# Gate weights of a mixture-of-experts layer applied on ScalarE, three chunks summed on GpSimd, transposes in place of diagonal matmuls

## The chip, the cores and the metric

One core of one Trainium2 chip runs the whole kernel. The metric is device microseconds of one execution; three runs of the kernel before gave a median of 283.02 us (281.72 to 285.43). The profile is of one further execution that took 280.89 us.

## What is computed

An activation x (4 batches of 256 tokens, 256 channels) passes four residual layers, each fed with a layernorm: a selective state-space layer (conv, silu, a scan over 256 tokens with 16 states per channel), a mixture of eight experts with the best two of eight gates, an attention whose weights come from a second input, and a low-rank layer with eight softmax gates. The second layer is the one changed:

```python
logits = x @ router_w + router_b
topk_vals, topk_idx = top_k(logits, 2)
full_w = sum(one_hot(topk_idx, 8) * softmax(topk_vals)[..., None])
h = einsum('td,edf->etf', xf, expert_w) + expert_b
combined = einsum('etf,te->tf', silu(h), full_w)
out = combined @ proj_w + proj_b
y = x + out;  y = norm_w * y / sqrt(mean(y*y) + eps)
```

## The kernel before, in words

All data stay in SBUF in float32. The scan layer works by batch b (0 to 3), everything behind it by unit j (0 to 7; two halves of 128 tokens per batch). Each engine walks one list of pieces; the table WHEN (lines 60 to 141) gives each piece its slots in that list, one per batch or unit, so the order on each engine is written out by hand, and `at(piece, k)` asks whether the present slot is that piece. Engines meet only by semaphores, and an engine that waits holds up all that stands behind in its list.

**The scan**, 16 times per batch (n): ScalarE makes exp(delta*A) in one of two PSUM banks (`dA`, L597 to L601), GpSimd multiplies du by the broadcast row B (`dBu`, L458), VectorE runs the scan (L783) and multiplies by the row C (`g`, L796), and TensorE adds the transposed product to the bank yT (`gT`, L989: four float32 transposes, accumulating in PSUM). After n = 15 VectorE gates the sum (L803) and GpSimd adds x (L467); the units 2b and 2b+1 can then begin.

**A unit**: normalise (`xn1`), transpose (`xn1T`), split into two float32r parts (`xh` on ScalarE L613, `xl` on VectorE L818), six small matmuls for the eight gates (`logit`), then four chunks of two experts (`expert`, L1014 to L1033: seven matmuls of 512 columns into one of the two banks hE). Chunk c may start when the product of chunk c-2 has been taken out of its bank (L1027). For each chunk ScalarE takes tanh(h/2) (`silu`, L603 to L607) and VectorE makes (1 + tanh) * h (`eg`, L713). Beside that VectorE finds the two best gates (L822 to L833), ScalarE their exponential (L617) and GpSimd the eight weights of each token, `whalf` (`gden`, L482 to L493). GpSimd then writes eight 128x128 diagonal matrices of these weights, `wdiag` (L500). TensorE multiplies each expert's product with its diagonal (`combT`, L1035 to L1049: four matmuls per chunk, 16 per unit, all into one bank): this weighs, sums and transposes at once. Behind it come `proj`, the norms and the layers three and four (`xn2T`, `xm`, `xn3T`, `h1`, `lg2`, `vx`, `avxT`, `o`), which end in `xout` and a store.

TensorE's matmuls all go through the helper in L908; in the trace a float32 matmul shows as two records and a float32 transpose as one. All transfers are issued from SyncE in the order of its list: the rows of B and C by quarter of a batch (`BC`), the store and reload of `BC_rows`, and `eb_rows`, the experts' biases, which wait for a split on VectorE (`split_small`).

Of the kernel before, what the change touches and what calls it, by code (L numbers as in the profile page):

```python
# [32 lines left out]
P = 128  # L33
B, L, D, C = 4, 256, 256, 128
H = D // P
# [30 lines left out]
    "pool": {  # L66
        "g_rstd": ((0, 9, 30, 46),), "du": ((1, 18, 42, 75),),
        "dBu": ((2, 20, 47, 77), (3, 21, 48, 79), (4, 23, 49, 83), (5, 24, 54, 85), (6, 26, 56, 89), (7, 28, 57, 90),
# [14 lines left out]
        "q": ((26, 56, 101, 129),), "aexp": ((29, 61, 114, 134),), "att": ((32, 65, 117, 147),),  # L83
        "attT": ((34, 67, 121, 164),), "xh": ((41, 64, 83, 107, 137, 158, 173, 183),),
        "silu": ((45, 70, 89, 119, 146, 160, 174, 191), (51, 74, 95, 123, 148, 163, 177, 192), (52, 78, 99, 126, 153,
            167, 180, 193), (57, 79, 104, 128, 156, 169, 182, 195)), "gexp": ((48, 73, 98, 127, 150, 162, 175, 190),),
        "combT": ((62, 90, 112, 142, 168, 176, 185, 198),), "yss": ((66, 93, 120, 145, 171, 179, 188, 200),),
        "xn2T": ((76, 103, 133, 154, 178, 186, 196, 205),), "xn3T": ((92, 122, 141, 165, 184, 194, 202, 207),),
        "h1": ((94, 125, 143, 170, 187, 199, 204, 209),), "alpha": ((108, 131, 149, 172, 189, 201, 206, 210),),
        "avxT": ((115, 135, 155, 181, 197, 203, 208, 211),),  # L90
# [1058 lines left out]
```

## Time and profile before

| | |
|---|---|
| median of three runs | 283.02 us |
| the profiled execution | 280.89 us |
| its span, first to last instruction | 279.1 us |
| last scan output summed on TensorE (last `gT`) | 213.15 us after the span's start |
| busy share of the span: PE, DVE, ACT, POOL | 86%, 80%, 54%, 55% |

The span is what the trace covers; 1.8 us of the execution lie around it. PE is TensorE's matmuls, DVE VectorE, ACT ScalarE, POOL GpSimd and SP SyncE. A row of a timeline gives the start in us from the span's start, the duration, the engine, the line, the operation, what it writes and reads, the count, and in brackets the idle time of its engine ahead of it with what ended it. The duration of pipelined instructions overlaps the next one's; the distance of two starts is what one costs.

### The profile page before, as it was taken

The page shows a single profiled execution, that of the slowest core. Times are in us where ns is not written, and L with a number is a line of the kernel's source. Part 1 is how long each engine was busy: PE and PEld are TensorE (multiplying, and loading weights), DVE is VectorE, ACT ScalarE, POOL GpSimd, SP SyncE. Part 2 cuts the span into 40 slices and gives each one's busy share as a digit, 9 for nine tenths or more (in the row PEclk, how much of TensorE's full clock was granted, in tenths as well). Part 3 has the DMA queues.
Part 4 walks back from the last instruction along what each step waited for, and adds up shares of the span by engine and source line. Part 5 has one row for each costly group of instructions (what it writes and reads, how often), then busy time and mean ns, then how long its engine had stood idle before and what let it go on. Part 6 is the DMA issues. An engine that isn't in the chain of part 4 may idle for free.

```text
span 279.1 us, 4324 instructions
## 1 busy us (share of the span) xinstructions
PE 238.9 (86%) x1324; PEld 193.7 (69%) x1324; DVE 223.0 (80%) x472; ACT 149.4 (54%) x414; POOL 152.5 (55%) x183
## 2 busy tenths in 40 slices
PE   7574846639789889699899999999999999999894
PEld 5453534428567868478779787996988889797752
DVE  2198898699999989999999999998987555743622
ACT  2256568664677885438578857475345142232230
POOL 3015567475769676838687669467862182340100
PEclk9965885776999999979999999999999999999999
DMA  7839239303198000029500050000000000000001
GB/s 263 369 124 382 94 119 354 137 0 113 39 255 353 2 4 0 0 67 312 230 0 2 1 152 19 20 0 4 0 19 4 1 0 21 0 0 21 19 0 39
DMA packets 7526, 24.70 MB, mean 89 GB/s; under 512 B 1224, under 2 KB 2896, under 8 KB 7120
## 3 DMA queue, kind: packets, MB, share of 16 engines
q1 hardware_dynamic: 7504, 24.44, 24.8%
q8 instruction: 10, 0.16, 0.2%
q14 instruction: 12, 0.10, 0.1%
HBM read 23.24 MB, written 1.18 MB: 88 GB/s over the span
## 4 chain that ended last, share of the span: by engine, by line
PE 33%; DVE 13%; issue 4%; ACT 2%; POOL 0%; POOLq 0%; DVEq 0%; ACTq 0%
PE hE L908 10%; PE pB L908 6%; DVE dA L783 5%; PE pA L908 5%; PE pP L908 5%; PE dA L908 4%; PE yT L989 2%; DVE hC L796 2%; DVE ew_raw L713 1%; PE pB L996 1%; DVE ew_raw L890 1%; PE dA L996 1%; PE pA L996 1%; DVE gap L828 0%; ACT L559 0%
## 5 line engine op out<-in xcount | busy, mean ns | idle before, releaser
L458 POOL TENSOR_TENSOR dBu<-du,Brep 128x512 f32<-128x512 f32 x64 | 84.2, 1323 | 31.2 <-DVE dA L783 29.3
L783 DVE TENSOR_TENSOR_SCAN dA<-dA,dBu 128x512 f32<-128x512 f32 x64 | 77.4, 1219 | 2.8 <-ACT dA L599 2.6
L599 ACT ACTIVATE dA<-delta,negA_n 128x256 f32<-128x256 f32 (+1 forms) x128 | 55.1, 463 | 0.0
L989 PE MATMUL yT<-early_sb,hC 128*128 128x128 f32 x256 | 41.7, 301 | 5.5 <-DVE hC L796 5.2
L796 DVE TENSOR_TENSOR hC<-dA,Crep 128x512 f32<-128x512 f32 x64 | 42.8, 680 | 1.8 <-PE yT L989 1.4
L989 PEld LDWEIGHTS yT<-early_sb,hC 128*128 128x128 f32 x256 | 33.4, 155 | 13.5 <-DVE hC L796 9.9
L597 ACT ACTIVATE dA<-zero 128x1 f32<-128x1 f32 x64 | 10.9, 170 | 38.0 <-DVE hC L796 38.0
L908 PE MATMUL hE<-ew_hi,xh 128*128 128x512 f32 x64 | 27.4, 428 | 0.6 <-DVE logit L822 0.5
L607 ACT ACTIVATE ew_raw<-hE 128x512 f32<-128x512 f32 x32 | 19.0, 592 | 15.5 <-PE hE L908 15.5
L713 DVE SCALAR_TENSOR_TENSOR ew_raw<-ew_raw,hE 128x512 f32<-128x512 f32 x32 | 21.5, 677 | 5.7 <-ACT ew_raw L607 5.6
L908 PE MATMUL hE<-ew_lo,xh 128*128 128x512 f32 x64 | 25.3, 395 | 0.0
L908 PE MATMUL hE<-ew_hi,xl 128*128 128x512 f32 x64 | 25.2, 394 | 0.0
L908 PE MATMUL pA<-ew_raw 128*128 128x128 f32 x192 | 23.8, 275 | 0.0
L908 PEld LDWEIGHTS pA<-ew_raw 128*128 128x128 f32 x192 | 22.8, 192 | 0.2
L908 PE MATMUL pP<-ctx,early_sb 128*128 128x256 f32 x64 | 17.5, 434 | 5.4 <-DVE gate L755 3.8
L908 PEld LDWEIGHTS pP<-ctx,early_sb 128*128 128x128 f32 x64 | 13.9, 224 | 8.5 <-DVE gate L755 4.2
L500 POOL TENSOR_TENSOR ew_raw<-early_sb,whalf 128x1024 f32<-128x1024 f32 x8 | 15.3, 1907 | 0.2
L908 PEld LDWEIGHTS hE<-ew_hi,xh 128*128 128x128 f32 x64 | 12.1, 189 | 4.1 <-DVE ew_raw L713 1.7
L434 POOL TENSOR_TENSOR brstd<-bve,neg_half 128x1 f32<-128x1 f32 x8 | 4.5, 557 | 18.4 <-DVE bve L705 18.4
L908 PEld LDWEIGHTS hE<-ew_lo,xh 128*128 128x128 f32 x64 | 12.0, 188 | 2.9
L908 PEld LDWEIGHTS hE<-ew_hi,xl 128*128 128x128 f32 x64 | 12.1, 189 | 1.8
L908 PE MATMUL hE<-eb_rows,ones2r 128*128 128x512 f32 x32 | 12.6, 395 | 0.0
(179 smaller groups left out, 469.1 us busy)
## 6 DMA issues: line engine op xcount, KB each, us to landing
Brep<-BC_rows SPq DMA_DIRECT2D x16, 512.0 KB, 7.5
Crep<-BC_rows SPq DMA_DIRECT2D x16, 512.0 KB, 8.3
ew_raw<-experts SPq DMA_DIRECT2D x1, 2048.0 KB, 10.4
late_sb<-late SPq DMA_DIRECT2D x1, 1950.0 KB, 10.2
xin<-x SPq DMA_DIRECT2D x1, 1024.0 KB, 12.4
out<-xout SPq DMA_DIRECT2D x8, 128.0 KB, 1.9
early_sb<-early SPq DMA_DIRECT2D x1, 763.0 KB, 4.6
ctx<-ctxT SPq DMA_DIRECT2D x1, 512.0 KB, 6.8
```

The costliest lines, as they stand in the source:

```text
L434: nc.gpsimd.tensor_tensor(dst, src, neg_half[:, 0:src.shape[-1]], ALU.pow).then_inc(done.sem, 1)
L458: nc.gpsimd.tensor_tensor(dBu[:, n % 2], du[:, b % 2], rows(Brep, b, n).unsqueeze(1).to_broadcast([P, H, L]), ALU.mult).then_inc(dBu_done. ...
L500: nc.gpsimd.tensor_tensor(wdiag[:, :, :], ident.unsqueeze(1).to_broadcast([P, E, P]), whalf[:, j % 2, :].unsqueeze(2).to_broadcast([P, E, ...
L597: fn(dA[n % 2][:, L:L + 1], zero[:, :], ACT.Copy)
L599: i = fn(halves(dA[n % 2][:, :])[:, h, h:], delta[:, b % 2, h, h:], ACT.Exp, scale=negA_n[:, h * DS + n:h * DS + n + 1])
L607: fn(eth[:, c], hE[(c + 1) % 2][:, :], ACT.Tanh, scale=0.5).then_inc(eth_done.sem, 1)
L713: v.scalar_tensor_tensor(eg[:, c], eth[:, c], 1.0, hE[(c + 1) % 2][:, :], ALU.add, ALU.mult).then_inc(eg_done.sem, 1)
L783: v.tensor_tensor_scan(out=dA[n % 2][:, :], data0=dA[n % 2][:, :], data1=dBu[:, n % 2].rearrange("p h l -> p (h l)"), initial=0.0, op0=ALU ...
L796: v.tensor_tensor(hC[:, n % 2], halves(dA[n % 2][:, :]), rows(Crep, b, n).unsqueeze(1).to_broadcast([P, H, L]), ALU.mult).then_inc(g_done. ...
L908: return nc.tensor.matmul(out_, lhsT, rhs, start=first, stop=last, **kw)
L989: i = nc.tensor.matmul(halves(yT[:, :])[:, k, h * P:(h + 1) * P], hC[:, n % 2, h, k * P:(k + 1) * P], ident, is_transpose=True, start=Fals ...
L996: last = nc.tensor.transpose(dst[:, h * P:(h + 1) * P], src[:, h * P:(h + 1) * P], ident)
```

## The change

Two more ScalarE instructions per chunk multiply (1 + tanh) by the token's weight, as weight * tanh + weight, for each of the chunk's two experts. VectorE's instruction becomes a plain product. GpSimd no longer writes diagonals; it adds the products of the chunks 0, 1 and 2 into `esum`. TensorE transposes the two halves of `esum` and of chunk 3, two experts each, into the bank, accumulating. The table WHEN is new for every engine. SyncE's transfers of B and C have semaphores for even and odd batches, and `m_mv` waits for the `xn1` of the unit before.

```diff
     "sp": {
-        "BC": ((2, 8, 14, 19), (4, 9, 15, 20), (6, 11, 16, 21), (7, 13, 18, 23)), "late": ((3,),),
-        "eb_rows": ((10,),), "store": ((22, 24, 25, 26, 27, 28, 29, 30),),
+        "BC": ((2, 8, 14, 19), (4, 9, 15, 20), (6, 10, 16, 21), (7, 11, 17, 23)), "late": ((3,),),
+        "eb_rows": ((12,),), "store": ((22, 24, 25, 26, 27, 28, 29, 30),),
...
     "pool": {
-        "wdiag": ((36, 53, 70, 88, 101, 110, 117, 125),), "yrms": ((45, 65, 81, 97, 112, 118, 123, 129),),
+        "esum": ((38, 56, 76, 90, 107, 117, 127, 133), (40, 60, 77, 92, 108, 118, 128, 135)),
...
     "dve": {
-        "u": ((0, 24, 73, 139),), "experts_hi": ((1,), (2,), (3,), (6,), (9,), (10,), (14,), (27,)),
-        "experts_lo": ((4,), (5,), (7,), (12,), (15,), (19,), (42,), (69,)), "g_stats": ((8, 17, 79, 115),),
+        "experts_hi": ((0,), (1,), (3,), (5,), (8,), (11,), (12,), (15,)), "u": ((2, 29, 84, 141),),
+        "experts_lo": ((4,), (6,), (9,), (13,), (14,), (16,), (17,), (18,)), "g_stats": ((7, 21, 46, 131),),
...
-        "eg": ((84, 122, 174, 224, 273, 310, 340, 383), (97, 136, 175, 231, 282, 313, 345, 384), (98, 146, 191, 244,
-            292, 319, 347, 386), (103, 150, 193, 250, 296, 324, 351, 390)),
+        "eg": ((91, 132, 188, 231, 276, 317, 352, 386), (96, 137, 193, 238, 281, 322, 358, 387), (101, 147, 197, 242,
+            288, 330, 360, 388), (105, 154, 201, 250, 294, 334, 361, 390)),
...
     "pe": {
-            167), (22, 56, 111, 175), (23, 59, 113, 177), (25, 63, 117, 180), (26, 65, 118, 181), (27, 66, 120, 184)),
-        "q": ((16, 45, 98, 125),), "en": ((20, 49, 109, 133),), "attT": ((24, 61, 122, 178),),
-        "xn1T": ((34, 57, 81, 105, 140, 166, 190, 204),),
-        "expert": ((37, 62, 86, 115, 144, 172, 194, 215), (40, 67, 87, 119, 155, 173, 195, 216), (43, 68, 96, 127,
-            156, 174, 196, 217), (48, 73, 97, 128, 157, 179, 199, 218)),
-        "logit": ((38, 60, 85, 114, 145, 171, 193, 214),),
-        "combT": ((50, 77, 106, 138, 165, 186, 202, 219), (51, 78, 107, 141, 168, 187, 203, 223), (52, 79, 108, 147,
-            169, 189, 205, 224), (54, 80, 112, 149, 170, 191, 207, 225)),
-        "proj": ((58, 90, 116, 151, 183, 198, 210, 230),), "xn2T": ((69, 100, 131, 159, 197, 209, 222, 236),),
-        "xm": ((71, 102, 135, 163, 200, 211, 229, 237),), "xn3T": ((89, 124, 148, 176, 206, 221, 232, 240),),
+            (22, 52, 100, 157), (23, 58, 106, 164), (24, 61, 107, 165), (25, 62, 113, 169), (27, 64, 114, 170)),
+        "q": ((18, 48, 94, 131),), "en": ((21, 55, 101, 140),), "attT": ((26, 63, 119, 175),),
+        "xn1T": ((31, 54, 80, 108, 136, 156, 179, 193),), "logit": ((34, 57, 83, 111, 139, 160, 182, 197),),
+        "expert": ((35, 59, 84, 112, 142, 161, 183, 201), (40, 60, 86, 116, 143, 167, 185, 202), (43, 68, 96, 123,
+            148, 172, 187, 205), (47, 69, 98, 127, 149, 173, 188, 206)),
+        "combT": ((50, 78, 104, 132, 158, 177, 191, 209), (53, 79, 105, 134, 159, 178, 192, 212)),
+        "proj": ((56, 81, 109, 137, 163, 181, 196, 214),), "xn2T": ((70, 99, 126, 151, 180, 189, 210, 220),),
...
@@ gpsimd @@
-                    nc.gpsimd.tensor_tensor(wdiag[:, :, :], ident.unsqueeze(1).to_broadcast([P, E, P]),
-                                            whalf[:, j % 2, :].unsqueeze(2).to_broadcast([P, E, P]), ALU.mult).then_inc(wdiag_done.sem, 1)
+                for c in range(1, CHUNKS - 1):
+                    if (j := at("esum", c - 1)) is None:
+                        continue
+                    wait(pool, eg_done, j, c + 1)
+                    if c == 1:
+                        wait(pool, combT_mm, j - 1)
+                        nc.gpsimd.tensor_tensor(esum, eg[:, 0], eg[:, 1], ALU.add).then_inc(esum_done.sem, 1)
+                    else:
+                        wait(pool, esum_done, j, c - 1)
+                        nc.gpsimd.tensor_tensor(esum, esum, eg[:, c], ALU.add).then_inc(esum_done.sem, 1)
@@ scalar, silu_part @@
                     wait(act, combT_mm, j - 1)
+                    wait(act, esum_done, j - 1)
                     fn(eth[:, c], hE[(c + 1) % 2][:, :], ACT.Tanh, scale=0.5).then_inc(eth_done.sem, 1)
+                    wait(act, eth_done, j, 2 * c + 1)
+                    wait(act, whalf_done, j)
+                    for k in range(2):
+                        w = whalf[:, j % 2, 2 * c + k:2 * c + k + 1]
+                        i = fn(eth[:, c, k * D:(k + 1) * D], eth[:, c, k * D:(k + 1) * D], ACT.Identity, scale=w, bias=w)
+                    i.then_inc(eth_done.sem, 1)
@@ vector, weighted_silu @@
-                wait(dve, eth_done, j, c + 1)
-                v.scalar_tensor_tensor(eg[:, c], eth[:, c], 1.0, hE[(c + 1) % 2][:, :], ALU.add, ALU.mult).then_inc(eg_done.sem, 1)
+                wait(dve, eth_done, j, 2 * c + 2)
+                v.tensor_tensor(eg[:, c], hE[(c + 1) % 2][:, :], eth[:, c], ALU.mult).then_inc(eg_done.sem, 1)
@@ tensor @@
-                for c in range(CHUNKS):
+                for c, part in enumerate((esum, eg[:, CHUNKS - 1])):
...
                     for k in range(2):
                         for h in range(H):
-                            i = mm(bank_a(j)[:, h * P:(h + 1) * P], eg[:, c, k * D + h * P:k * D + (h + 1) * P], wdiag[:, 2 * c + k],
+                            i = nc.tensor.matmul(bank_a(j)[:, h * P:(h + 1) * P], part[:, k * D + h * P:k * D + (h + 1) * P], ident, is_transpose=True,
```

In the new lists the pieces on TensorE between unit 6's `logit` (182) and its third `expert` (187) are `expert` 183, `xm` of unit 4 (184), `expert` 185 and `avxT` of unit 3 (186); the pieces between unit 7's last `expert` (206) and its `proj` (214) are `h1` of unit 5, `o` of unit 4, `combT`, `xn2T` of unit 6, `lg2` of unit 5, `combT` and `xm` of unit 6. Moved behind the last `gT` (slot 184 before, 170 now) are `h1` of unit 3 (182 before, 171 now), `attT` of batch 3 and the chunks 2 and 3 of unit 5's `expert`; moved ahead of unit 7's last `expert` are `avxT` of unit 4 and `xn3T` of unit 5. On VectorE the last `g` has slot 318 before and 315 now, and the pieces that pass from ahead of it to behind it are two of unit 5's four `eg` and the small `arec` of batch 3; none passes the other way.

## Rows read from the trace of the kernel before

**Rows 1.** Page, busy time by engine: us, share of the span, instructions.

```profile
PE 238.9 (86%) x1324; PEld 193.7 (69%) x1324; DVE 223.0 (80%) x472; ACT 149.4 (54%) x414; POOL 152.5 (55%) x183
```

**Rows 2.** Windows, busy us by engine in five stretches, then granted clock, DMA share, GB/s.

```profile
60.00:120.00 60.00, 49.32 (x273) 39.86 (x274) 58.45 (x107) 38.87 (x106) 43.69 (x47) 0.93 0.27 89
120.00:183.00 63.00, 61.66 (x390) 52.41 (x389) 62.41 (x129) 42.84 (x126) 45.07 (x51) 0.98 0.28 89
183.00:213.40 30.40, 30.24 (x188) 25.69 (x187) 26.23 (x60) 16.29 (x48) 19.16 (x26) 1.00 0.02 6
213.40:258.00 44.60, 44.58 (x265) 37.23 (x264) 24.91 (x85) 13.46 (x40) 16.16 (x28) 1.00 0.02 7
258.00:279.10 21.10, 15.93 (x79) 11.13 (x78) 7.96 (x26) 5.02 (x15) 1.65 (x3) 1.00 0.06 19
```

**Rows 3.** Waits of VectorE from 183 to 213.4: us in total, times, longest.

```profile
DVE dA L783 <- ACT dA L599: 1.3, 1, 1.3
DVE ew_raw L713 <- ACT ew_raw L607: 1.0, 3, 0.4
DVE ew_raw L890 <- PE pB L908: 0.7, 1, 0.7
DVE logit L822 <- PE hE L908: 0.5, 1, 0.5
```

**Rows 4.** Timeline of ScalarE, the transfer of batch 3's attention out of PSUM.

```profile
208.65 0.60 ACT L585 ACTIVATE attT<-pP 128x512 f32<-128x512 f32 x1 [2.56 <-PE pP L914]
```

**Rows 5.** Groups by line and form: busy us, mean ns of one, idle before.

```profile
L908 PE MATMUL pA<-ew_raw 128*128 128x128 f32 x192 | 23.8, 275 | 0.0
L908 PE MATMUL pP<-ew_raw 128*128 128x128 f32 x64 | 8.0, 276 | 0.0
L989 PE MATMUL yT<-early_sb,hC 128*128 128x128 f32 x256 | 41.7, 301 | 5.5 <-DVE hC L796 5.2
L607 ACT ACTIVATE ew_raw<-hE 128x512 f32<-128x512 f32 x32 | 19.0, 592 | 15.5 <-PE hE L908 15.5
L580 ACT ACTIVATE aexp<-aexp,arec 128x256 f32<-128x256 f32 x8 | 3.6, 503 | 0.3 <-DVE arec L776 0.3
L713 DVE SCALAR_TENSOR_TENSOR ew_raw<-ew_raw,hE 128x512 f32<-128x512 f32 x32 | 21.5, 677 | 5.7 <-ACT ew_raw L607 5.6
L796 DVE TENSOR_TENSOR hC<-dA,Crep 128x512 f32<-128x512 f32 x64 | 42.8, 680 | 1.8 <-PE yT L989 1.4
L500 POOL TENSOR_TENSOR ew_raw<-early_sb,whalf 128x1024 f32<-128x1024 f32 x8 | 15.3, 1907 | 0.2
L467 POOL TENSOR_TENSOR x<-y,xin 128x512 f32<-128x512 f32 x4 | 5.1, 1274 | 8.3 <-DVE y L803 8.3
L597 ACT ACTIVATE dA<-zero 128x1 f32<-128x1 f32 x64 | 10.9, 170 | 38.0 <-DVE hC L796 38.0
```

**Rows 6.** Timeline of TensorE: last `gT`, then unit 7's experts, `combT`, `avxT` and `proj`.

```profile
212.72 0.60 PE L989 MATMUL yT<-early_sb,hC 128*128 128x128 f32 x4
...
240.35 0.47 PE L908 MATMUL hE<-ew_hi,xh 128*128 128x512 f32 x1
...
246.99 1.05 PE L908 MATMUL pP<-ew_raw 128*128 128x128 f32 x8
247.88 0.60 PE L996 MATMUL pB<-early_sb,ew_raw 128*128 128x128 f32 x4
248.32 0.38 PE L996 MATMUL dA<-early_sb,xn 128*128 128x128 f32 x2
...
255.37 1.03 PE L908 MATMUL pP<-late_sb,combT 128*128 128x256 f32 x4
```

**Rows 7.** Timeline of VectorE, unit 7's gate logits read from the bank.

```profile
240.53 0.17 DVE L822 TENSOR_TENSOR logit<-hE,late_sb 128x8 f32<-128x8 f32 x1 [0.52 <-PE hE L908]
```

**Rows 8.** Timeline of GpSimd, unit 7's eight weights written.

```profile
243.79 0.20 POOL L493 TENSOR_TENSOR whalf<-pick 128x8 f32<-128x8 f32 x1
```

**Rows 9.** Waits of SyncE's queue: us in total, times, longest.

```profile
SPq L410 <- DVE eb_lo L696: 22.0, 1, 22.0
```

More of the change, by code:

```diff
@@ L83 @@
[L83 to L87, printed above, removed]
@@ L88 @@
[L88 to L90 removed]
+        "uth": ((0, 11, 40, 76),), "dtBC": ((1, 14, 44, 82),), "sp_pos": ((2, 19, 52, 85),),
+        "sp_abs": ((3, 16, 48, 86),), "sp_exp": ((4, 22, 60, 87),), "sp_log": ((5, 27, 63, 93),),
+        "zth": ((6, 21, 54, 96),),
[3 rows of a table added]
@@ new lines @@
+        "q": ((25, 58, 105, 136),), "aexp": ((30, 65, 116, 163),), "att": ((32, 69, 120, 168),),
+        "attT": ((34, 71, 131, 171),), "xh": ((39, 62, 89, 114, 139, 156, 173, 184),),
+        "gexp": ((42, 68, 95, 118, 142, 161, 176, 189),),
+        "silu": ((45, 73, 100, 122, 144, 162, 178, 191), (49, 74, 103, 125, 146, 166, 179, 192), (53, 78, 106, 127,
+            150, 169, 181, 195), (56, 81, 109, 133, 152, 170, 182, 196)),
+        "combT": ((61, 88, 112, 138, 157, 172, 185, 199),), "yss": ((67, 92, 115, 140, 165, 177, 187, 201),),
@@ L91 @@
+        "xn2T": ((79, 108, 130, 151, 175, 183, 198, 205),), "xn3T": ((97, 121, 145, 164, 186, 193, 202, 207),),
+        "h1": ((99, 123, 149, 167, 188, 197, 204, 209),), "alpha": ((102, 128, 153, 174, 190, 200, 206, 210),),
+        "avxT": ((110, 134, 159, 180, 194, 203, 208, 211),),
     },
     "dve": {
-        "u": ((0, 24, 73, 139),), "experts_hi": ((1,), (2,), (3,), (6,), (9,), (10,), (14,), (27,)),
-        "experts_lo": ((4,), (5,), (7,), (12,), (15,), (19,), (42,), (69,)), "g_stats": ((8, 17, 79, 115),),
@@ L95 @@
-        "zn": ((11, 35, 90, 138),), "delta": ((13, 50, 109, 200),), "gate": ((16, 40, 94, 179),),
-        "scan": ((18, 60, 126, 216), (21, 63, 137, 219), (22, 67, 140, 235), (26, 72, 151, 243), (29, 75, 155, 251),
[6 rows of a table removed]
-            121, 215, 318)), "amax": ((48, 104, 205, 245),), "arec": ((55, 111, 210, 263),), "split_small": ((58,),),
-        "gated": ((61, 133, 217, 320),), "m_stats": ((64, 70, 143, 149, 222, 266, 325, 334),),
-        "m_mv": ((66, 83, 145, 159, 225, 267, 326, 349),), "m_ve": ((68, 89, 147, 172, 227, 281, 327, 350),),
@@ new lines @@
+        "experts_lo": ((4,), (6,), (9,), (13,), (14,), (16,), (17,), (18,)), "g_stats": ((7, 21, 46, 131),),
+        "zn": ((10, 36, 69, 167),), "delta": ((19, 54, 114, 191),), "gate": ((20, 43, 102, 180),),
+        "scan": ((22, 61, 126, 224), (24, 64, 136, 227), (26, 65, 140, 235), (27, 75, 143, 241), (31, 78, 149, 245),
[6 rows of a table added]
+            125, 217, 315)), "amax": ((51, 115, 211, 310),), "arec": ((57, 119, 218, 320),),
+        "gated": ((62, 128, 226, 319),), "m_stats": ((66, 74, 134, 145, 232, 264, 325, 332),),
@@ L205, in build @@
         eg = eth
-        wdiag = ew_raw[:, 2048:3072].rearrange("p (e c) -> p e c", e=E)
+        esum = ew_raw[:, 2048:2560]
         avx = ew_raw[:, 3072:3584].rearrange("p (k r) -> p k r", k=K)
@@ L345, in build @@
         BC_out = sig("BC_out", 16)
-        B_in, C_in = ([sig("%s_in%d" % (n, k), 16) for k in range(B_PARTS)] for n in "BC")
+        B_in, C_in = ([[sig("%s_in%d%s" % (n, k, odd), 16) for k in range(B_PARTS)] for odd in ("_even", "_odd")] for n in "BC")
         dt_mm, sp_abs_done, sp_exp_done, sp_log_done = sig("dt_mm"), sig("sp_abs_done"), sig("sp_exp_done"), sig("sp_log_done")
@@ L808, in slot @@
                 if (j := at("m_mv")) is not None:
+                    wait(dve, xn1_done, j - 1)
                     aggregate(mmv, mst, m_stats, m_mv, j)
@@ L1038, in slot @@
                     if c == 0:
-                        wait(pe, wdiag_done, j)
+                        wait(pe, esum_done, j)
                         wait(pe, x3_done, j - 1 if j <= FREED else j - 2)
```

65 lines of the change are left out of this document (30 added, 35 removed), and 41 rows, old and new, of the table WHEN.

## The prediction

> **What bounds the kernel now.** I read the busy shares first [rows 1]: TensorE 86%, VectorE 80%, so neither alone explains the time. The reader then needs the table by stretches [rows 2], which shows two regimes. From 60 to 183 us VectorE is busy 58.45 of 60 and 62.41 of 63 us: it carries the scans, and TensorE, though nearly as busy, is waited for little. From 213.4 to 258 us TensorE is busy 44.58 of 44.60 us and VectorE little more than half: the scans are over and the last units queue for TensorE. Between the two, from 183 to 213.4, TensorE is full (30.24 of 30.40) and VectorE is not (26.23, so 4.2 idle); what VectorE waits for there is TensorE itself, or ScalarE [rows 3]. The largest of these, 1.3 us for `dA`, is again TensorE's lateness: ScalarE stood 2.56 us in front of batch 3's `attT` until TensorE delivered it, and the next `dA` was queued behind [rows 4]. The last 21 us are the last unit's chain.
>
> So I cut the span at the end of the last `gT`, called G: it starts at 212.72, four transposes cost 0.43 to 0.44, so G = 213.15 [rows 6]. Ahead of G VectorE sets the pace, behind it TensorE. The span is 279.1, so 65.95 us lie behind G.
>
> **Part 1, diagonals become transposes (TensorE).** `combT` shows 192 + 64 = 256 records, 32 per unit, two for each of 16 float32 matmuls; the accumulating transposes of `gT` show 256 records for 256 transposes [rows 5]. Price them by starts, not by durations, which overlap: eight `combT` records go from 246.99 to 247.88, 0.89 us; four transposes from 247.88 to 248.32, 0.44 [rows 6]. A unit pays 4 x 0.89 = 3.56 before and 8 x 0.11 = 0.88 after, so 2.68 less, 21.4 over eight units. The new transposes have the form of `gT`, so the price is a measured one. (The Trainium skill, "TensorE: Matmul & The Clock Gate", section Terms, calls transpose mode four times faster for FP32; the rows show half a matmul's cost, not a quarter. By the page a unit would save another 0.43 us; the rows decide.)
>
> How much of the 21.4 counts? Ahead of G, where five units' `combT` lie, TensorE's saving helps only as far as VectorE waits for it. Behind G three units' `combT` lie in either order: 12 x 0.89 = 10.7 goes, 6 x 0.44 = 2.6 comes. But the new lists push work over the line: `h1` of unit 3 (eight records of 128 columns, 0.89 like a `combT` chunk), batch 3's `attT` (four transposes, 0.44) and two expert chunks (28 matmuls from 240.35 to 246.99, so 1.66 a chunk [rows 6]): 4.65 comes back. Net behind G: -8.0 + 4.65 = -3.4 us.
>
> It comes off in one place. Unit 7's last expert ends at 246.99 and its `proj` starts at 255.37, 8.4 us later [rows 6]. Between them the new list has 2.68 less `combT`, and `avxT` (0.44) and `xn3T` (0.22) now stand earlier: -3.3, so `proj` would start 5.0 us after the last expert. Is its input there? Behind the last expert come tanh 0.59, two weightings 0.9, the product 0.69: 2.2 us with hand-offs not counted; GpSimd's second sum, fed 1.66 earlier, ends at about 1.8. The transposes stand some 2.6 us behind the last expert in the list (`h1` 0.89, and `o`, eight records of 256 columns, 1.76), so yes. From `proj` on the chain is the one of before, 23.7 us. Between G and the last expert the work is the same, 33.8 us.
>
> **Part 2, the weighting on ScalarE.** 64 instructions of 128x256 with scale and bias both from a column. No row has that form. The nearest has a scale from a column (L580), 503 ns; below, two halves can't cost less than one tanh of 512 columns, 592 ns, so 296 each; so 64 x 0.296 = 19 to 64 x 0.503 = 32 us. I take 0.45 each, nearer to L580 because that is the same function on the same shape, a little less for the overlap within a pair: 28.8 us, 0.9 per chunk [rows 5]. (The Trainium skill, "ScalarE: Activation LUTs", section What ACT_TABLE_LOAD costs, gives an ACTIVATE 186 ns plus 0.833 per column, about 93 more for each column operand, and an overlap of about 93 back to back. An estimate by that page is 492 ns each, 31.5 us, 0.98 per chunk; that would move the sum ahead of G by some tenths. It speaks against the change, not enough to turn it.)
>
> Ahead of the last `dA` lie 20 of the 32 chunks (units 0 to 4), so 18.0 us more ScalarE: 38.87 + 42.84 + 16.29 = 98.0 busy of 153.4 becomes 116, 76% [rows 2]. What hides it is ScalarE's idle time in front of `dA`, 38.0 us of waiting for VectorE's `hC` [rows 5]. Where that cover is missing, a `dA` stands 0.9 us later and a scan waits. Bounds: 0, all hidden; 20 x 0.9 = 18.0, nothing hidden. I take 1.3, one such stall as rows 3 and 4 show when ScalarE was held up, since three quarters load leaves room and a `dA` is normally one scan early.
>
> **Part 3, the new wait for `whalf`.** The weighting of chunk 0 now needs the token weights, which before only the diagonals needed. From unit 7's logits at 240.53 to `whalf`, 243.79 + 0.20, is 3.5 us [rows 7, 8]. Queued behind the waiting ScalarE are the other chunks, and behind chunk 0's product is expert chunk 2, which needs the bank. From logits to a free bank: 3.5 + 0.9 + 0.69 and some 0.3 of hand-offs = 5.4. In unit 6 TensorE has two chunks, `xm` (four records of 256 columns, 0.87 at twice the price of 128) and `avxT` to do meanwhile: 3.3 + 0.87 + 0.44 = 4.6, so it stands 0.8. In unit 7 `h1`, `vx` and `lg2` lie in between too, no stall. Ahead of G it falls into VectorE's regime, at nothing unless ScalarE holds a `dA` behind it; that is the slow rival.
>
> **Part 4, GpSimd and VectorE.** Eight `wdiag` of 1.907 (15.3) go, sixteen sums of 1.274 (20.4, by L467, the same shape) come: 5.1 us more on an engine busy 55% [rows 1, 5]. What hides it is its waiting for VectorE; uncovered it would cost 0.64 per unit. VectorE's product stays: 677 ns before, 680 for a plain product with one operand in PSUM (L796) [rows 5]. But two `eg` move from ahead of the last `g` to behind it: 2 x 0.60 plus a small one = -1.3 ahead of G (starts again: an instruction of 0.68 hands on after 0.60). The splits of the expert weights all move ahead of the first scan, the same work, where VectorE otherwise waits; nothing, between -1 and +1.
>
> **Part 5, transfers and order.** SyncE stood 22.0 us in front of `eb_rows` [rows 9]; two quarters of batch 1 now go out before it. No row shows a wait for those two quarters, so 0. `eb_rows` itself now comes with unit 0 and may delay its first expert by up to 1 us, in VectorE's regime: 0. The wait of `m_mv` is on VectorE's own earlier work: 0.
>
> **The sum.** Ahead of G: -1.3 (Part 4), and of the 4.2 idle from 183 to 213.4 I take back 3.4, since by then TensorE has 13.4 us less to do (five units) and 4.65 put off, and the waits there come down to TensorE's lateness [rows 3, 4]; plus 1.3 (Part 2). G moves by -3.4 to 209.7. Behind G: -3.3 + 0.8 = -2.5, and I take -2.6 with hand-offs that the fewer waits of `combT` drop. Span 279.1 - 6.0 = 273.1; with the 1.8 around it 274.9. The profiled run took 280.89 against a median of 283.02, a factor 1.0076: 277.0 us, 2.1% faster. A measurement of this kernel can tell about 2% from no change, 5.7 us, so the forecast lies just on that border.
>
> **The rivals.**
> *The gate on ScalarE* (slower). With tanh, two weightings and the wait for `whalf` in one slot, ScalarE comes late to `dA` and every scan behind it slips. For: VectorE has no slack from 60 to 183 [rows 2], and a held ScalarE did cost a scan [rows 3, 4]. Against: 38.0 us of ScalarE's time before `dA` is waiting [rows 5]. Without it G would be 213.15 - 1.3 - 3.4 = 208.45; 63.35 lie behind. It is slower by 2% from a span of 284.7, so from 12.9 us of stalls, 0.65 per chunk of the 0.9 added. At 0.75 per chunk: 208.45 + 15.0 + 63.35 = 286.8, a time of 291.
> *TensorE's saving falls into VectorE's shadow* (no change that can be told). The idle of 183 to 213.4 turns out to be order, not TensorE; it stays and small stalls of 2 come: G = 213.8, span 277.2, time 281. For: VectorE's work ahead of G is the same but for 1.3. Against: rows 3 and 4 name TensorE.
> *Everything comes off.* No stall on ScalarE, all 4.2 back and another 3 from VectorE's small gaps: G = 204.7, span 268, time 272. Against: VectorE is 98% busy from 60 to 183, so little more can be there.
> That the change would not do what it says is hardly a rival: 128 fewer float32 matmuls on TensorE are certain.
>
> **How the numbers follow.** Forecast case (273.5 to 279.5): 0.48, of it 0.28 under 277.4, which is 2% faster, and 0.20 above. Shadow (279.5 to 288.7): 0.21. Everything: 0.18. ScalarE's gate: 0.13. Faster 0.28 + 0.18 = 0.46, same 0.20 + 0.21 = 0.41, slower 0.13. The range goes from 270.5, about the bound where all idle is gone, to 287, where some 60% of ScalarE's added time would show. The forecast's own range is 273.5 to 279.5.
>
> **What would show it.** Right: `combT` 64 records of 0.11; TensorE no longer full before G and VectorE still above 95% from 60 to 183; G near 210; `proj` of unit 7 some 5 us behind its last expert; 23.7 us from there. Wrong: VectorE's waits for `dA` above 5 us, a ScalarE that sits in front of the weighting waiting for GpSimd, experts waiting for `eg`, or G later than 213.

## The result, and the profile after

The changed kernel takes 269.74 us (median; 269.21 to 271.21) against 283.21 (281.72 to 285.43): a ratio of 0.9526, interval 0.9453 to 0.96. The forecast was 277.0, with 270.5 as the lower end of its range. Its profiled execution took 269.21 us, its span is 267.4. Some executions of a kernel fall in a slower state; the medians and ratios here and below are of the others.

The page of the changed kernel, busy time by engine, then the chain that ended last by engine:

```profile
PE 219.3 (82%) x1132; PEld 169.2 (63%) x1132; DVE 223.5 (84%) x472; ACT 181.5 (68%) x478; POOL 156.9 (59%) x191
...
DVE 35%; PE 19%; issue 16%; ACT 13%; POOL 2%; DVEq 0%; POOLq 0%; ACTq 0%
```

Against [rows 1] TensorE has 19.6 us less, ScalarE 32.1 more, VectorE the same 223. The chain, with PE at 33% and DVE at 13% before, now runs mostly on VectorE.

Windows of the changed kernel, columns as in [rows 2]: the same stretches, then the whole stretch from the first scan to the start of batch 3's gated output (`gated`, VectorE's first piece behind the scans).

```profile
60.00:120.00 60.00, 48.40 (x257) 36.99 (x255) 58.02 (x105) 45.85 (x122) 44.27 (x50) 0.95 0.19 72
120.00:183.00 63.00, 57.74 (x336) 46.48 (x335) 62.97 (x136) 52.76 (x145) 50.95 (x60) 1.00 0.23 73
183.00:213.40 30.40, 28.18 (x161) 22.35 (x160) 27.20 (x62) 22.52 (x63) 18.05 (x23) 1.00 0.02 5
213.40:258.00 44.60, 41.95 (x217) 32.30 (x217) 25.78 (x84) 23.99 (x60) 15.72 (x28) 1.00 0.03 10
...
25.95:202.86 176.91, 145.96 (x788) 113.82 (x787) 173.28 (x325) 137.49 (x375) 129.00 (x142) 0.93 0.27 94
```

TensorE is no longer full anywhere [rows 2]. The last line is the one to read. Its counterpart in the kernel before, windows again, the second and third line for later use:

```profile
26.75:213.35 186.60, 161.95 (x933) 133.34 (x931) 176.17 (x330) 119.69 (x338) 127.38 (x138) 0.93 0.26 88
...
120.00:127.00 7.00, 7.00 (x48) 5.98 (x46) 6.97 (x17) 2.96 (x11) 3.23 (x3) 0.85 0.45 106
127.00:134.00 7.00, 7.00 (x43) 5.94 (x43) 7.00 (x11) 5.89 (x18) 5.79 (x6) 1.00 1.00 356
```

Batch 3's gated output starts at 202.86, not 213.35: 10.5 us earlier. The first scan starts 0.8 earlier (it wanders between 25.95 and 27.94 from run to run of this order), VectorE's work in the stretch is 2.9 shorter (176.17 to 173.28; a sum of unlike things, see the last section), and the time in which VectorE is not busy there falls from 10.43 to 3.63, 6.8 us. Call this last number the gap; it is the measure in all that follows.

Timeline of TensorE, changed kernel: the last `gT`, the last expert's last matmul, unit 7's transposes into `combT` and its `proj`.

```profile
201.57 1.03 PE L999 MATMUL yT<-early_sb,hC 128*128 128x128 f32 x8
...
238.63 0.40 PE L918 MATMUL hE<-eb_rows,ones2r 128*128 128x512 f32 x1
238.87 1.05 PE L918 MATMUL dA<-xn3T,late_sb 128*128 128x128 f32 x8
...
241.49 0.60 PE L1057 MATMUL pP<-early_sb,ew_raw 128*128 128x128 f32 x4
...
242.51 0.63 PE L1057 MATMUL pP<-early_sb,ew_raw 128*128 128x128 f32 x4
...
243.84 1.03 PE L918 MATMUL pP<-late_sb,combT 128*128 128x256 f32 x4
```

Eight records from 201.57 cost 0.87, so G = 202.44, 10.7 earlier than before [rows 6]. `proj` starts 243.84 - 238.87 = 5.0 us behind the last expert (8.4 before), and from there to the end it is 23.6. But the last expert ends 36.4 behind G, against 33.8. So 64.96 us lie behind G, 1.0 less than before.

Groups of the changed kernel by line and form:

```profile
L615 ACT ACTIVATE ew_raw<-ew_raw,whalf 128x256 f32<-128x256 f32 x64 | 35.0, 594 | 4.8 <-POOL whalf L493 3.8
L722 DVE TENSOR_TENSOR ew_raw<-hE,ew_raw 128x512 f32<-128x512 f32 x32 | 21.7, 679 | 7.6 <-ACT ew_raw L615 7.4
L599 ACT ACTIVATE dA<-zero 128x1 f32<-128x1 f32 x64 | 10.5, 164 | 22.4 <-DVE hC L805 22.1
L500 POOL TENSOR_TENSOR ew_raw<-ew_raw 128x512 f32<-128x512 f32 x8 | 10.4, 1305 | 3.1 <-DVE ew_raw L722 3.1
L1057 PE MATMUL pA<-early_sb,ew_raw 128*128 128x128 f32 x48 | 6.9, 278 | 1.3 <-POOL ew_raw L503 0.8 <-DVE x L877 0.3
```

The transposes replaced the matmuls with diagonals at the price of `gT`. ScalarE's waiting for `hC` in front of `dA` went from 38.0 [rows 5] to 22.1: these 15.9 us take up half of ScalarE's 32.1 us of new work.

### The profile page after: what moved, and what is told of

Read it like the earlier page. It is cut to its first block, busy times and chain, and to the rows that moved or that the text cites. A ratio compares the mean times of both kernels' runs of the same rounds, so it can differ in the third digit from the quotient of the medians.

```text
span 267.4 us, 4055 instructions
## 1 busy us (share of the span) xinstructions
PE 219.3 (82%) x1132; PEld 169.2 (63%) x1132; DVE 223.5 (84%) x472; ACT 181.5 (68%) x478; POOL 156.9 (59%) x191
## 4 chain that ended last, share of the span: by engine, by line
DVE 35%; PE 19%; issue 16%; ACT 13%; POOL 2%; DVEq 0%; POOLq 0%; ACTq 0%
DVE dA L792 11%; DVE hC L805 7%; PE hE L918 5%; PE dA L918 4%; ACT dA L601 4%; DVE ew_raw L722 3%; ACT ew_raw L615 3%; PE pB L918 3%; PE pP L918 2%; DVE xn L718 2%; ACT ew_raw L610 2%; PE yT L999 1%; ACT L601 1%; ACT L561 1%; DVE ew_raw L900 1%
## 5 line engine op out<-in xcount | busy, mean ns | idle before, releaser
L458 POOL TENSOR_TENSOR dBu<-du,Brep 128x512 f32<-128x512 f32 x64 | 82.7, 1300 | 30.4 <-DVE dA L792 28.0
L999 PE MATMUL yT<-early_sb,hC 128*128 128x128 f32 x256 | 41.2, 295 | 13.3 <-DVE hC L805 13.1
L999 PEld LDWEIGHTS yT<-early_sb,hC 128*128 128x128 f32 x256 | 31.6, 151 | 22.2 <-DVE hC L805 18.7
L615 ACT ACTIVATE ew_raw<-ew_raw,whalf 128x256 f32<-128x256 f32 x64 | 35.0, 594 | 4.8 <-POOL whalf L493 3.8
L918 PE MATMUL hE<-ew_hi,xh 128*128 128x512 f32 x64 | 28.3, 442 | 4.4 <-DVE ew_raw L722 4.1
L722 DVE TENSOR_TENSOR ew_raw<-hE,ew_raw 128x512 f32<-128x512 f32 x32 | 21.7, 679 | 7.6 <-ACT ew_raw L615 7.4
L599 ACT ACTIVATE dA<-zero 128x1 f32<-128x1 f32 x64 | 10.5, 164 | 22.4 <-DVE hC L805 22.1
L918 PE MATMUL pP<-ctx,early_sb 128*128 128x256 f32 x64 | 16.7, 420 | 3.9 <-DVE gate L764 2.4
L918 PEld LDWEIGHTS pP<-ctx,early_sb 128*128 128x128 f32 x64 | 13.2, 213 | 6.7 <-DVE gate L764 2.7
L500 POOL TENSOR_TENSOR ew_raw<-ew_raw 128x512 f32<-128x512 f32 x8 | 10.4, 1305 | 3.1 <-DVE ew_raw L722 3.1
L503 POOL TENSOR_TENSOR ew_raw<-ew_raw 128x512 f32<-128x512 f32 x8 | 10.3, 1284 | 3.3 <-DVE ew_raw L722 3.1
L434 POOL TENSOR_TENSOR grstd<-gve,neg_half 128x2 f32<-128x2 f32 x4 | 3.3, 824 | 13.9 <-DVE gve L734 13.9
```

The costliest lines, as they stand in the source:

```text
L458: nc.gpsimd.tensor_tensor(dBu[:, n % 2], du[:, b % 2], rows(Brep, b, n).unsqueeze(1).to_broadcast([P, H, L]), ALU.mult).then_inc(dBu_done. ...
L500: nc.gpsimd.tensor_tensor(esum, eg[:, 0], eg[:, 1], ALU.add).then_inc(esum_done.sem, 1)
L503: nc.gpsimd.tensor_tensor(esum, esum, eg[:, c], ALU.add).then_inc(esum_done.sem, 1)
L599: fn(dA[n % 2][:, L:L + 1], zero[:, :], ACT.Copy)
L615: i = fn(eth[:, c, k * D:(k + 1) * D], eth[:, c, k * D:(k + 1) * D], ACT.Identity, scale=w, bias=w)
L722: v.tensor_tensor(eg[:, c], hE[(c + 1) % 2][:, :], eth[:, c], ALU.mult).then_inc(eg_done.sem, 1)
```

## The experiments

Ratios are to the kernel before, measured beside each run (its median there lay between 281.7 and 283.2 us), with their 95% intervals; the changed kernel stands at 0.9526.

**Order alone: `diag_neworder`.** The changed kernel's lists with the arithmetic of before (diagonals on GpSimd, sixteen matmuls, no weighting on ScalarE).

```diff
-                    wait(act, whalf_done, j)
...
-                v.tensor_tensor(eg[:, c], hE[(c + 1) % 2][:, :], eth[:, c], ALU.mult).then_inc(eg_done.sem, 1)
+                v.scalar_tensor_tensor(eg[:, c], eth[:, c], 1.0, hE[(c + 1) % 2][:, :], ALU.add, ALU.mult).then_inc(eg_done.sem, 1)
...
+                                i = mm(bank_a(j)[:, h * P:(h + 1) * P], eg[:, c, k * D + h * P:k * D + (h + 1) * P], wdiag[:, 2 * c + k],
```

> The old arithmetic (diagonals written on GpSimd, 16 float32 matmuls per unit, no weighting on ScalarE) in the new order of every engine; three chunks' diagonal matmuls at the first combT slot, the fourth at the second. Theory (two causes: the new order gains some 4 us in batch 0, where no changed instruction runs, and TensorE's saving gains the rest): a span of 275 to 280, ratio 0.98 to 1.0. Rival, the order alone did it: 266 to 271, ratio about 0.955. Rival, TensorE's saving alone: 279 or more, and batch 0's gated output at 66 to 67 us as before.

Measured: 286.17 us, 1.0116 [1.0032, 1.02]. Windows, first scan to batch 3's gated output:

```profile
27.65:213.82 186.17, 158.54 (x906) 127.72 (x905) 172.85 (x325) 117.05 (x333) 125.90 (x137) 0.93 0.25 89
```

The work of VectorE is as short as in the changed kernel, but the gap is 13.3. The new order by itself is worth nothing; it is slightly worse. Waits of VectorE, 26 to 214:

```profile
DVE xl L818 <- ACT xh L612: 5.1, 3, 2.3
DVE dA L782 <- ACT dA L598: 4.5, 3, 2.5
DVE logit L822 <- PE hE L908: 2.2, 1, 2.2
```

They return below, nearly the same, when only TensorE is made heavy again.

**TensorE's saving alone: `before_pe_light`.** The kernel before, old lists, with a light `combT`: eight transposes a unit, as in the changed kernel. It leaves out the weighting and the second expert of each chunk; GpSimd still writes the diagonals.

```diff
-                    for k in range(2):
-                        for h in range(H):
-                            i = mm(bank_a(j)[:, h * P:(h + 1) * P], eg[:, c, k * D + h * P:k * D + (h + 1) * P], wdiag[:, 2 * c + k],
...
+                    for h in range(H):
+                        i = nc.tensor.matmul(bank_a(j)[:, h * P:(h + 1) * P], eg[:, c, h * P:(h + 1) * P], ident, is_transpose=True,
...
```

> The kernel before in its old order, with combT alone made light: per chunk two transposes of the first expert's half in place of four float32 matmuls with diagonals, so eight transposes per unit as in the changed kernel; GpSimd still writes the diagonals, ScalarE and VectorE do what they did. It leaves out the weighting and the second expert of each chunk. TensorE has 21.4 us less to do. Theory A, TensorE's time counts by itself because it and VectorE both sit on the path ahead of G: 270 to 273 us, G 9 to 11 us earlier than in the kernel before. Theory B, the old order can't use it and the new order is needed: 276 to 279, G at most 4 earlier (with what lies behind G shorter by some 8 us less what the old order holds). The step of the prediction (ahead of G only VectorE's visible idle comes back): the same as theory B ahead of G.

Measured: 283.73 us, 1.0055 [1.0001, 1.0109]. 21.4 us less on TensorE, and no gain at all: theory A falls, and B promised too much. Windows of this kernel:

```profile
27.81:218.13 190.32, 156.78 (x813) 124.21 (x811) 175.74 (x330) 119.78 (x338) 127.02 (x138) 0.89 0.25 86
...
120.00:127.00 7.00, 3.80 (x20) 2.04 (x20) 7.00 (x15) 2.16 (x7) 2.09 (x4) 0.98 0.14 43
127.00:134.00 7.00, 6.84 (x23) 5.48 (x24) 5.26 (x11) 4.02 (x13) 4.85 (x5) 0.50 0.99 315
...
213.40:240.00 26.60, 23.09 (x124) 18.03 (x124) 17.36 (x51) 9.77 (x28) 11.47 (x18) 0.99 0.02 6
```

The gap is 14.6, larger than the 10.4 of before. Two things go with the lost saving. From 120 to 127 TensorE, lighter now, is busy 3.80 of 7 us (7.00 before), and in the next 7 us its granted clock is 0.50, the lower of its two levels, 1.2 GHz (1.00, 2.4 GHz, before); VectorE then stands too (busy 5.26 of 7). And behind the scans TensorE, full before, waits for VectorE's pieces. Its waits from 213 to 260:

```profile
PE hE L996 <- DVE xn L709: 2.1, 2, 1.8
PE pB L996 <- DVE xn L709: 1.1, 1, 1.1
PE pP L1045 <- DVE ew_raw L713: 0.6, 1, 0.6
```

That fits lists which bring these norms when a heavy TensorE wanted them. From batch 3's gated output to the end it is 65.4 us, against 65.75 before.

**TensorE's saving taken back: `pe_filled`.** The changed kernel with twelve float32 matmuls of the identity ahead of each unit's first transposes, 2.66 us a unit, 21 in all.

```diff
                     if c == 0:
+                        for _ in range(12):
+                            mm(bank_a(j)[:, D:D + P], ident, ident, True, True)
```

> The changed kernel with 12 float32 matmuls of the identity per unit ahead of its transposes, into columns of the bank that proj overwrites: 24 records of 0.11 us, 2.66 us a unit, just what the transposes saved on TensorE, 21 us in all. Theory (TensorE's saving is worth 6 to 8 us): 6 to 9 us longer than the changed kernel, most of it behind the last gT. Rival (TensorE was not the bound, the order did it): under 3 us longer. Rival (TensorE is the bound throughout): 15 to 21 us longer.

Measured: 289.5 us, 1.021 [1.0089, 1.0332], 20 us over the changed kernel, for 21 us of TensorE. My theory until then, that most of the gain ahead of G came from the order and TensorE counted only behind, fell with it.

**Where TensorE counts: `pe_filled_early`, `pe_filled_late`, `pe_filled_early_half`.** The same filler in units 0 to 4 only (below), in units 5 to 7 only, and with six matmuls in units 0 to 4.

```diff
-                        for _ in range(12):
+                        for _ in range(12 if j < 5 else 0):
```

> The changed kernel with twelve float32 matmuls of the identity added behind combT in units 0 to 4 only, 13.3 us more on TensorE, all ahead of G. If TensorE's time ahead of G counts for what it is: G later by 9 to 12 us, time 279 to 282. If VectorE sets the pace ahead of G and TensorE has room there, as the prediction's step had it: G later by at most 4, time at most 274.

> The changed kernel with the same twelve matmuls in units 5 to 7 only, 8.0 us more on TensorE, all behind G. Both views put TensorE on the path there: time 276 to 278, G where it was. The two fillers should add up to the 20 us that the filler in all units cost; if they add to much less, the loss comes only when the delay of the early units meets the late ones.

> The changed kernel with six float32 matmuls of the identity (1.33 us) in place of twelve in units 0 to 4: 6.7 us more on TensorE ahead of G. Twelve cost 10.8 us. If each us on TensorE counts alike: 275 us. If TensorE has a slack of some 4 us ahead of G that has to be used up first (7 us of transposes, 4.4 of them ahead of G, moved G by 0.5 only): 271 to 273.

Measured: 280.53 (0.9939 [0.9904, 0.9974]), 277.18 (0.9792 [0.9699, 0.9885]) and 273.88 us (0.9719 [0.9638, 0.98]). Late, 8.0 us of TensorE cost 7.4. Early, 13.3 cost 10.8, 6.7 cost 4.1. Early and late together make 18.2 of the 19.8 that the filler in all units cost. First scan to batch 3's gated output, windows, first of the early filler, then of its half:

```profile
26.07:214.13 188.06, 162.42 (x906) 130.07 (x905) 174.03 (x324) 137.39 (x375) 129.09 (x142) 0.92 0.25 88
```

```profile
27.36:207.52 180.16, 155.68 (x847) 124.03 (x846) 172.80 (x325) 137.43 (x375) 128.00 (x142) 0.91 0.26 92
```

Against 176.91 the stretch grows by 11.2 with twelve and 3.3 with six, so the second six cost 7.9 for 6.7 and the first six half of theirs. By these traces the new order has some 3 to 4 us of room on TensorE ahead of G, and beyond it each microsecond counts. How TensorE's lateness reaches VectorE is in the waits of VectorE in the early filler, 26 to 214:

```profile
DVE xl L828 <- ACT xh L622: 6.1, 3, 2.3
DVE dA L792 <- ACT dA L601: 4.4, 3, 2.5
DVE logit L832 <- PE hE L918: 2.2, 1, 2.2
```

In the changed kernel the same view, 26 to 202, has 2.2 for `dA` and 0.6 for the bank yT, and nothing above 1.2 at a time. The releaser named is ScalarE for the most part, but only TensorE was touched.

**The weighting: `no_weight`.** The changed kernel without the two weightings and without the wait for `whalf`; it leaves out the gate weights and the 1 in 1 + tanh.

```diff
-                    wait(act, whalf_done, j)
-                    for k in range(2):
-                        w = whalf[:, j % 2, 2 * c + k:2 * c + k + 1]
-                        i = fn(eth[:, c, k * D:(k + 1) * D], eth[:, c, k * D:(k + 1) * D], ACT.Identity, scale=w, bias=w)
```

> The changed kernel without the two weighting instructions per chunk and without ScalarE's wait for the token weights; what is left out is the weighting by the gates, and silu lacks its (1 +). Theory (ScalarE's 35 us are hidden ahead of the last gT, and the wait for the weights costs TensorE 2 to 3 us of stalls behind it): the last gT within 1 us of 202.4, the end 2 to 4 us earlier. Rival (ScalarE gates the scans): the last gT 4 us or more earlier, the end 6 us or more earlier.

Measured: 266.76 us, 0.9423 [0.9344, 0.9501]: about 1% under the changed kernel, the intervals just overlapping. The stretch to batch 3's gated output is 176.65 us, against 176.91: what of the 35 us on ScalarE lies ahead of G is hidden but for 0.3. From there to the last expert's last matmul it is 34.6 against 35.8: 1.1 us show behind G. The medians differ by 3.0; the traces show these 1.4 of it. The rival of ScalarE's gate is out.

**The sums on GpSimd: `no_gpsimd_sums`.** All four chunks transposed, sixteen transposes a unit, nothing summed on GpSimd.

```diff
-                        nc.gpsimd.tensor_tensor(esum, eg[:, 0], eg[:, 1], ALU.add).then_inc(esum_done.sem, 1)
...
-                for c, part in enumerate((esum, eg[:, CHUNKS - 1])):
...
+                    for q in ((0, 1, 2), (3,))[c]:
+                        wait(pe, eg_done, j, q + 1)
```

> The changed kernel without the sums on GpSimd: all four chunks are transposed, sixteen transposes per unit in place of eight, so TensorE has 0.88 us more per unit, 7.0 in all, and GpSimd 20 us less. If TensorE's time counts nearly in full: 275 to 277 us, so the sums on GpSimd are worth some 6 us, a third to a half of the gain. If the saving ahead of G lies in VectorE's shadow: 2 to 3 us over the changed kernel, 272 to 273. If the sums on GpSimd held something up: no slower than 270.

Measured: 272.61 us, 0.9629 [0.9555, 0.9702]: 2.9 over the changed kernel. Of TensorE's 7.0 the 4.4 ahead of G moved batch 3's gated output by 0.5 (177.39), within the room found above, and the 2.6 behind cost 2.3 (66.81 us from there to the end, against 64.54). So the sums are worth some 3 us, nearly all behind G.

**The splits of the expert weights: `before_splits_early` and `after_splits_late`.** The kernel before with all splits ahead of the first scan, and the changed one with four of them put back.

```diff
-        "experts_hi": ((1,), (2,), (3,), (6,), (9,), (10,), (14,), (27,)),
+        "experts_hi": ((0,), (1,), (3,), (5,), (8,), (11,), (12,), (15,)),
...
-        "experts_lo": ((4,), (5,), (7,), (12,), (15,), (19,), (42,), (69,)),
+        "experts_lo": ((4,), (6,), (9,), (13,), (14,), (16,), (17,), (18,)),
```

> The kernel before with one edit of VectorE's list: all splits of the expert weights ahead of the first scan, in the order of the changed kernel up to its first scan. Theory (the splits fill VectorE's waiting time ahead of the first scan): first scan no later than 26.8 us, batch 0's gated output 1.5 to 2.5 us earlier than 66.7, the end 1 to 3 us earlier, ratio 0.99 to 0.995. Rival (worth nothing, as the prediction had it): the same within 0.5 us.

> The changed kernel with four of the sixteen splits of the expert weights put back to where the old list of VectorE had them: one behind the third scan, one behind the first, one behind the tenth, one behind batch 0's gated output. If the early splits are part of the gain, VectorE's idle time from the first scan to batch 0's gated output goes from 1.2 back towards 3.9 and its work there grows by some 2: 272 to 274 us. If they are worth nothing, as in the old order: 269 to 271.

Measured: 281.72 us, 0.995 [0.9902, 0.9997], and 271.19, 0.9652 [0.9592, 0.9711]. In the old order batch 0's gated output stays where it was (66.66 us, 66.68 before). In the new one 1.25 us of VectorE's work return to the stretch, which grows by 0.4 (177.30). The time is 1.4 over the changed kernel's (1.3% by the two ratios, whose intervals just touch). In the traces the first scan starts 1.3 later, which wanders from run to run, and behind batch 3's gated output nothing changes (64.5 in both): 0.4 is what the traces give to the splits.

**Why the old order gets nothing: `light_late`, `light_but_unit1`, `light_kept_busy`.** Variants of `before_pe_light`: light in units 5 to 7 only; light in all but unit 1; light everywhere, with TensorE kept busy through its wait for `u` of batch 3. The first two choose between the two forms of `combT` by unit (`j < 5` or `j == 1` takes the matmuls); the third is this:

```diff
                 if (b := at("dtBC")) is not None:
+                    for _ in range(10 if b == B - 1 else 0):
+                        mm(pB[:, 0:P], ident, ident, True, True)
                     wait(pe, u_done, b)
```

> The kernel before in its old order with the light combT in units 5 to 7 only, so 8.0 us less on TensorE, all of it behind G; it leaves out the weighting and each chunk's second expert in these units. The prediction's step (behind G TensorE sets the pace, 44.58 of 44.60 us busy): 275 to 278 us, G as before. Rival, the old order's waits for VectorE and ScalarE take the place of TensorE's work: 281 to 283, with TensorE idle 3 us or more between G and unit 7's last proj.

> The kernel before in its old order with the light combT (two transposes per chunk, the weighting and each chunk's second expert left out) in all units but unit 1, which keeps its sixteen matmuls with diagonals; 2.7 us more on TensorE than with all units light. Theory, the clock: with all units light TensorE's granted clock was 0.74 from 120 to 140 us (0.95 before) after it had stood idle between 118 and 127, and that ate the saving of this stretch; with unit 1 heavy the stretch is at 0.90 or more again, the third gated output comes 48 to 49.5 us after the second (51.1 with all light, 47.95 before), time 281 to 283.5. Rival, the old order alone holds the saving, whatever the clock: 285 to 286, or later by the 2.7 us.

> The kernel before in its old order with the light combT in all units (the weighting and each chunk's second expert left out), and ten float32 matmuls of the identity (2.2 us) put in front of batch 3's dtBC, where TensorE stood 2.3 us waiting for u; nothing that is computed hangs on them. If TensorE's fall to half its clock behind that wait (0.50 granted from 127 to 134 us) is what made batch 2's stretch long: the clock there is 0.9 or more, the third gated output comes 47.5 to 49 us after the second (51.1 without the ten), and the time is 2 to 3 us shorter than with all units light, 282.5 to 283.5. If the order alone holds it, the stretch stays at 51 and the time at 285 to 286.

Measured: 285.23 us (1.01 [1.0009, 1.0191]), 284.91 (1.014 [1.0067, 1.0214]) and 287.3 (1.0199 [1.0112, 1.0287]). With `light_late` the prediction's view of the stretch behind G falls for the old order: 8 us off an engine that was busy 44.58 of 44.60 us [rows 2] gave nothing back; where they went no trace here shows. The windows of the other two, `light_but_unit1` first:

```profile
120.00:127.00 7.00, 5.67 (x42) 4.62 (x43) 7.00 (x16) 2.20 (x8) 2.09 (x4) 1.00 0.16 52
127.00:134.00 7.00, 6.72 (x39) 5.29 (x39) 6.97 (x14) 5.48 (x18) 5.72 (x6) 1.00 1.01 318
```

```profile
120.00:127.00 7.00, 4.35 (x21) 2.76 (x21) 7.00 (x16) 2.95 (x11) 3.21 (x3) 0.86 0.40 105
127.00:134.00 7.00, 7.00 (x24) 5.67 (x24) 5.27 (x12) 3.86 (x12) 4.38 (x5) 0.50 1.00 363
```

With unit 1 heavy the clock stays at 1.00 and the third gated output comes 47.98 us after the second, as before (47.95), where it took 51.13 with all units light: with 2.7 us more work on TensorE this stretch was 3.1 shorter. The time did not follow: the stretches ahead of the second and of the fourth gated output were 0.9 and 1.6 longer than with all light, with a granted clock of 0.81 from 100 to 120 (0.93 with all light). Keeping TensorE busy through its wait for `u` did not help: the wait was gone, the clock fell all the same, and the stretch was 51.14. So the wait for `u` is not what makes the clock fall; what differs from the run with unit 1 heavy is the light `combT` and two waits of 0.87 and 1.07 us in it and right behind it. In these runs of the old order a lower clock goes with one part of the lost saving, and waits of the order with another. How they share is open: the single executions of `before_pe_light` run from 281.88 us at a granted clock of 0.915 to 286.0 at 0.892, and carried on by that slope to the 0.921 to 0.933 that the kernel before mostly had they would reach some 279 to 281. That is an estimate beyond what was run, and a loose one, as another took 283.7 at 0.890.

## Why the prediction was wrong

**The step that failed is the sum's first line**: "-1.3 (Part 4), and of the 4.2 idle from 183 to 213.4 I take back 3.4", plus 1.3 of stalls, so G at -3.4. G moved by -10.7. By the terms, up to batch 3's gated output: VectorE's work 2.9 shorter, not 1.3; the gap 6.8 smaller, not 2.1; the start 0.8 earlier, which is chance. The direction was right, and the sizes were not. The prediction looked for the gap in one stretch, where the waits were long enough to have names, and read the rest of the scans as saturated. The gap by batch, from one gated output to the next (batch 0 from the first scan), each stretch less VectorE's busy time in it:

| gap in us, batch | 0 | 1 | 2 | 3 |
|---|---|---|---|---|
| kernel before | 4.18 | 1.48 | 0.14 | 4.63 |
| `before_pe_light` | 4.44 | 2.04 | 3.73 | 4.37 |
| `diag_neworder` | 2.33 | 2.51 | 3.91 | 4.57 |
| `pe_filled_early` | 1.74 | 3.18 | 4.43 | 4.68 |
| changed kernel | 1.65 | 1.80 | 0.10 | 0.07 |

In batch 3 the whole 4.6 came back, where the sum took 3.4; the 1.3 of stalls did not come; and 2.5 came back in batch 0, which the sum never priced. Batch 0's stretch fell from 39.93 to 36.49 us, before any weighted chunk had run; the new lists with the old arithmetic reach 37.35 there, so most of this part is order.

Behind the sizes stands a premise: "Ahead of G VectorE sets the pace, behind it TensorE." `pe_filled_early` tests it. By the step, TensorE's 13.4 us ahead of G were worth 3.4; put back alone, 13.3 us cost 10.8.

**What the prediction could not see is that the parts don't add.** Four kernels make the square, by time and gap:

| | TensorE heavy | TensorE light |
|---|---|---|
| old order | 283.2 us, gap 10.4 | 283.7 us (ratio 1.0055), gap 14.6 |
| new order | 286.2 us (ratio 1.0116), gap 13.3 | 269.7 us (ratio 0.9526), gap 3.6 |

It priced each edit with the rest left as it was, and by that measure each is worth nothing or less. The gain is in both together: in the new order the gaps of batches 2 and 3 vanish only with the light TensorE, so there TensorE's microseconds do count ahead of G, beyond a room of 3 to 4. (The light corner of the old order leaves out the weighting and the sums; `no_weight` and `no_gpsimd_sums` put these at a cost and a gain of some 3 us.) "Ahead of G TensorE's saving helps only as far as VectorE waits for it" holds as a sentence; what VectorE would wait for under the new order could not be read from the old one's waits. The rival that came nearest, "everything comes off", has a span of 268 and was set back with "VectorE is 98% busy from 60 to 183": what it lacked was to be found ahead of 60 and behind 183. That its span is so close is in part luck: G came 2.3 earlier than its 204.7, and the time behind G was 1.6 longer than its 63.35.

**The rest, by its own steps.** Part 1: the price of 0.11 a transpose is right [rows 6], and `proj` 5.0 us behind the last expert as well. Part 2: 594 ns each and 1.1 a pair, so 0.55 each by pairs, over the forecast's 0.45 and over its upper bound of 503 ns; the stall of 1.3 ahead of G did not come, 1.1 came behind it. Part 3: the wait for `whalf` shows, 3.8 us in four waits, the longest 1.97; behind G TensorE then stands 1.5 us in three waits for products, against the 0.8 of the forecast:

```profile
199.69 1.10 ACT L615 ACTIVATE ew_raw<-ew_raw,whalf 128x256 f32<-128x256 f32 x2 [1.97 <-POOL whalf L493]
```

Part 4: the splits cost and gain little, as said; TensorE waits 0.8 us in all for the sums on GpSimd. Behind G the forecast was -2.6 and it became -1.0: the 3.4 in front of `proj` came off, and 2.6 came back between G and the last expert (1.1 of it the weighting with its wait), where 0.8 had been allowed and "the work is the same": TensorE is busy 34.7 us there, 33.8 before. The two errors, 7.3 too little ahead and 1.6 too much behind, make the 5.7 us by which the span was missed (273.1 against 267.4). The other 1.6 us between 277.0 and 269.74 is the factor from the profiled run to the median, 1.0076 as predicted and 1.002 here.

## What to carry to other kernels

When two engines are both nearly full and the order is written by hand, don't price a saving on one of them by the waits that the old order shows: those waits fit the old load. Bound it instead by the whole time in which the pacing engine is not busy, from its first piece to its last (10.4 us here, not the 4.2 of the stretch with visible waits), and give real weight to the case that a new order gets most of it. Here the lighter engine in the unchanged order gained nothing, and the order for the lighter engine lost with the heavy one, so test the square before crediting either.
